# Row sums of three groups in one stretch on TensorE, in place of two, in a DLRM tower

## The chip, the cores and the metric

The kernel runs on one core of a Trainium2 chip. The metric is the device time of one execution in microseconds (us). Three runs of the kernel before took 442.12, 442.14 and 442.55 us; the median is 442.14.

## What is computed

For 1024 rows, 32 embedding vectors of 64 floats are looked up in 32 tables. Every pair of fields (496 of them) gives one number, `pij[b, p] = sum over e, d of p[b, e] * kernel[d, p, e] * q[b, d]`. The 496 numbers go through a linear layer to 256 values; these and 16 dense features go through two ReLU layers (512 and 256 wide) and a last one of width 1. All in float32.

## The kernel before

The batch is cut into four *pieces* of 256 columns. In a piece, 64 *steps* cover all pairs of fields. A step is eight matmul records of line 833 (four matmuls, each of which runs as two) with the array cut into two tiles of 64x128: the moving fields are `pairs_sb`, the stationary ones the loaded `kernels`. It fills one of three *bank pairs* in PSUM (`BANK_PAIRS = 3`). VectorE (DVE) then multiplies the bank pair with the second fields (lines 618, 624, 628 and 630) and writes `products` in SBUF, in one of six group buffers. This frees the bank pair: before PE fills a bank pair, it waits until the fill three before has been used (`wait_bank_pair`, line 650).

Two steps are a *group*; a piece has 32 groups, 28 of "quads" and four of "inners". The products of a group are summed over partitions on PE with a selector of ones, into a PSUM bank, with the array cut into four tiles of 128x32 (line 735 for quads, 16 records; line 750 for inners, 12 records). In pieces 1 and 2 every fourth quads group is *folded* first: DVE adds its second half to its first (line 579), and the sums need only 8 records. From group 98 on (in piece 3) GpSimd (POOL) folds all quads groups (line 479), once its gathers are issued.

The groups are summed in *batches*: `reduce(b)` (line 756) waits for the products, then sums all groups of the batch. `REDUCE_AFTER` gives the step after which a batch is summed: its last step plus 3, or plus 4 or 6 where a group in it is folded by DVE or POOL (`LAGS`). So the instructions of PE are a fixed order of runs of steps and reduces. A batch has two groups, so there are 16 in a piece, 64 in all.

```
LAGS = {None: 3, "dve": 4, "pool": 6}
BATCHES = [(piece, (g, g + 1)) for piece in range(PIECES) for g in range(0, GROUPS, 2)]
```

DVE waits for `batch_reduced` before it writes a group buffer again (line 608). A fold of DVE is issued after the first step of the next group (line 636), in DVE's order.

*Takes* bring new fields in: GpSimd gathers rows of the tables (line 472, 16 cells), PE transposes them into a bank pair (line 709), ScalarE (ACT) copies them to `pairs_sb` (line 496), and SyncE (SP) moves them by DMA to `quads_sb` (line 438), in the same queue as the loads of the kernels (line 381), which run eight loads of two steps ahead. In pieces 1 to 3 a take has four pairs and stands right ahead of a reduce; which one is counted back in the list of reduces (`TAKE_LEAD`), so the place of a take follows from the batches.

The sums of three *tiles* of eight quads groups use the same PSUM bank one after another; ACT copies the bank (line 506) when the batch that ends a tile is summed. The tower's layers (lines 783, 794, 806) stand at the end; the first half of layer 1 is ahead of the last reduces.

Of the kernel before, what the change touches and what calls it, by code (L numbers as in the profile page):

```python
# [29 lines left out]
PIECES = BATCH // WIDTH  # L30
# [24 lines left out]
GROUPS = len(GROUP_ORDER)  # L55
# [54 lines left out]
FOLDS = {engine: [group for group, by in FOLDED_BY.items() if by == engine] for engine in ("dve", "pool")}  # L110


LAGS = {None: 3, "dve": 4, "pool": 6}
BATCHES = [(piece, (g, g + 1)) for piece in range(PIECES) for g in range(0, GROUPS, 2)]
BATCH_END = [GROUP_END[piece, groups[-1]] for piece, groups in BATCHES]
REDUCE_AFTER = {}
_after = 0
for _b, (_piece, _groups) in enumerate(BATCHES):
    _after = max(_after, BATCH_END[_b] + max(LAGS[FOLDED_BY.get((_piece, g))] for g in _groups))
    REDUCE_AFTER.setdefault(min(_after, len(STEPS) - 1), []).append(_b)  # L120
# [9 lines left out]

def batch_that_frees(piece, g):
    old = GROUPS * piece + g - GROUP_BUFFERS
    return old // 2 if old >= 0 else None


def last_group_of_tile(piece, tile):

    if tile == ROW_TILES - 1:
        g = GROUPS - 1
    else:  # L140
        g = GROUP_ORDER.index(("quads", POSITIONS * (tile + 1) - 1))
    return GROUPS // 2 * piece + g // 2


def step_pairs(k):
# [99 lines left out]
def dlrm_tower(nc, ids, ids_t, one_hot_row, tables, kernel_stream, w_rows, w_top1, b_rec, b_top1,  # L245
# [5 lines left out]
    with ExitStack() as ctx:  # L251
# [230 lines left out]
        def _(act):  # L482
# [21 lines left out]
            def copy_sums(piece, tile):  # L504
                act.wait_ge(batch_reduced, last_group_of_tile(piece, tile) + 1)
                nc.scalar.activation(sums[:, tile, columns_of(piece)], sums_bank(tile), ACT.Copy  # L506
                                     ).then_inc(sums_copied, 1)
# [16 lines left out]
            for k in range(len(STEPS)):  # L524
                for take in TAKES_BEFORE_STEP.get(k, []) + TAKES_BEFORE_SUMS.get(k, []):
                    copy_take(take)
                for b in REDUCE_AFTER.get(k, []):
                    for tile in range(ROW_TILES - 1):
                        if b == last_group_of_tile(BATCHES[b][0], tile):
                            copy_sums(BATCHES[b][0], tile)  # L530

# [36 lines left out]
        def _(dve):  # L568
            def add_last_sums(piece):
                cols = columns_of(piece)  # L570
                dve.wait_ge(dense_loaded, 16 * 4)
                dve.wait_ge(batch_reduced, last_group_of_tile(piece, ROW_TILES - 1) + 1)
                nc.vector.tensor_tensor(sums[:, ROW_TILES - 1, cols], sums_bank(ROW_TILES - 1),  # L573
                                        sums[:, ROW_TILES - 1, cols], ALU.add).then_inc(last_sums_added, 1)
# [25 lines left out]
            for k, (piece, g, i, units) in enumerate(STEPS):  # L600
# [5 lines left out]
                if i == 0 and batch_that_frees(piece, g) is not None:  # L606

                    dve.wait_ge(batch_reduced, batch_that_frees(piece, g) + 1)
# [28 lines left out]
                for b in REDUCE_AFTER.get(k, []):  # L637
                    if b == last_group_of_tile(BATCHES[b][0], ROW_TILES - 1):
                        add_last_sums(BATCHES[b][0])

# [290 lines left out]
```

## Time and profile before

| | |
|---|---|
| median of 3 runs | 442.14 us |
| the profiled execution | 442.76 us, its span 440.7 us |
| PE busy | 422.5 us, 96% of the span |
| DVE busy | 324.8 us, 74% |
| POOL busy | 308.3 us, 70% |
| ACT busy | 38.3 us, 9% |
| steps on PE (line 833) | 2048 records, 247.4 us |
| row sums on PE (lines 735 and 750) | 1456 and 192 records, 91.0 and 14.3 us |

The profile is one execution. "Busy" is the time in which an engine had an instruction under way; a matmul's end is modelled, so starts are safer to read than ends. A timeline merges neighbouring instructions of one line into a row: start, length, count. The time from the start of one PE row to the start of the next is what that run or reduce took.

### The profile page before, as it was taken

Reading aid. Unit: us, or ns where it says so; the run is one execution under the profiler, and the core shown is the slowest. Engines: PE = TensorE matmul, PEld = TensorE weight load, DVE = VectorE, ACT = ScalarE, POOL = GpSimd, SP = SyncE. Lnnn points to the kernel's source line nnn. Section 1 sums busy time; section 2 is a strip of 40 time slices with the busy share of each in tenths; the row PEclk is TensorE's granted clock in tenths of the full one; section 3 lists DMA queues with packets and bytes.
Section 4 is the critical chain, followed back from the end, with each engine's and each line's share of the span. In section 5 each row is a group of like instructions: output and inputs, shape, how many; then the busy total and the mean of one; then the engine's idle time right before and its main releaser. Section 6 shows DMA issues by size and latency. Waiting matters only on the chain.

```text
span 440.7 us, 9477 instructions
## 1 busy us (share of the span) xinstructions
PE 422.5 (96%) x4038; PEld 282.5 (64%) x4038; DVE 324.8 (74%) x319; ACT 38.3 (9%) x67; POOL 308.3 (70%) x283
## 2 busy tenths in 40 slices
PE   0989999999999899999999999999999999999997
PEld 0456677676777676776767667676777777654442
DVE  0517877778789889898897989999899989970000
ACT  1121011010000000000100010101000100001213
POOL 4777777777777777777777777777789999940000
PEclk9979999999999999999999999999999999999999
DMA  6253664344455454644553556454554353000000
GB/s 175 80 137 100 192 161 116 100 123 123 114 142 168 137 146 123 168 123 129 160 166 108 155 137 165 123 165 124 148 167 120 114 149 101 21 1 1 1 0 0
DMA packets 37255, 51.64 MB, mean 117 GB/s; under 512 B 8584, under 2 KB 16002, under 8 KB 37214
## 3 DMA queue, kind: packets, MB, share of 16 engines
q1 hardware_dynamic: 28356, 41.93, 31.6%
q0 software_dynamic: 8064, 8.27, 9.8%
q10 hardware_dynamic: 794, 0.84, 0.7%
q8 instruction: 32, 0.52, 0.5%
q14 instruction: 9, 0.07, 0.1%
HBM read 44.46 MB, written 0.00 MB: 101 GB/s over the span
## 4 chain that ended last, share of the span: by engine, by line
PE 89%; DVE 5%; issue 2%; DMA 2%; SPq 1%; ACT 1%; DVEq 0%; ACTq 0%
PE banks L833 50%; PE row_sums L735 19%; PE banks L783 6%; PE banks L709 4%; PE banks L794 3%; PE row_sums L750 3%; PE banks L683 2%; DVE products L618 2%; DMA quads_sb<-in_w_rows 2%; PE banks L694 1%; DVE products L630 1%; PE banks L718 1%; DVE products L624 1%; DVE products L579 1%; SPq L438 1%
## 5 line engine op out<-in xcount | busy, mean ns | idle before, releaser
L472 POOL DMA_INDIRECT gathered<-in_tbl,ids_sb x252 | 245.1, 973 | 81.5 <-issue 72.3
L618 DVE TENSOR_TENSOR products<-banks,quads_sb 128x1024 f32<-128x1024 f32 x224 | 260.1, 1216 | 47.0 <-PE banks L833 33.9
L833 PE MATMUL banks<-pairs_sb,kernels 64*128 64x256 f32 x2048 | 247.4, 388 | 2.6 <-ACT pairs_sb L496 1.4
L833 PEld LDWEIGHTS banks<-pairs_sb,kernels 64*128 64x128 f32 x2048 | 191.1, 188 | 56.4 <-issue 27.3
L735 PE MATMUL row_sums<-products,quad_selector 128*32 128x256 f32 x1456 | 91.0, 383 | 0.0
L479 POOL TENSOR_TENSOR products<-products 128x1024 f32<-128x1024 f32 x27 | 63.0, 2366 | 7.4 <-DVE products L618 7.2
L735 PEld LDWEIGHTS row_sums<-products,quad_selector 128*32 128x32 f32 x1456 | 41.1, 109 | 39.3 <-DVE products L618 10.6
L496 ACT ACTIVATE pairs_sb<-banks 128x256 f32<-128x256 f32 (+1 forms) x28 | 18.4, 659 | 181.6 <-PE banks L709 156.3
L783 PE MATMUL banks<-sums,w_head 128*128 128x512 f32 x64 | 27.9, 594 | 0.0
L643 DVE COPY quads_sb<-banks 1x128 f32<-1x128 f32 x2 | 0.6, 288 | 29.4 <-PE banks L806 29.4
L709 PE MATMUL banks<-identity_sb,gathered 128*128 128x128 f32 x126 | 20.0, 287 | 2.2 <-DVE products L618 1.1
L783 PEld LDWEIGHTS banks<-sums,w_head 128*128 128x128 f32 x64 | 12.1, 190 | 15.2 <-issue 15.2
L709 PEld LDWEIGHTS banks<-identity_sb,gathered 128*128 128x128 f32 x126 | 13.5, 142 | 12.5 <-issue 5.1
L683 PE MATMUL banks<-quads_sb 128*128 128x512 f32 x16 | 10.4, 808 | 10.3 <-DMA quads_sb<-in_w_rows 10.3
L624 DVE TENSOR_TENSOR products<-banks,pairs_sb 128x1024 f32<-128x1024 f32 x16 | 19.4, 1213 | 0.0
L579 DVE TENSOR_TENSOR products<-products 128x1024 f32<-128x1024 f32 x15 | 18.2, 1215 | 0.0
L506 ACT ACTIVATE sums<-row_sums 128x256 f32<-128x256 f32 x12 | 4.6, 384 | 156.1 <-PE row_sums L735 156.1
L750 PE MATMUL row_sums<-products,pair_selector 128*32 128x256 f32 x192 | 14.3, 381 | 0.0
L628 DVE TENSOR_TENSOR products<-banks,pairs_sb 64x512 f32<-64x512 f32 x16 | 11.1, 695 | 4.2 <-PE banks L833 3.8
L683 PEld LDWEIGHTS banks<-quads_sb 128*128 128x128 f32 x16 | 4.0, 260 | 15.2 <-DMA quads_sb<-in_w_rows 10.3
L584 DVE TENSOR_SCALAR products<-products,one_hot_row_sb 125x256 f32<-125x256 int32 x16 | 5.1, 391 | 10.5 <-DMA one_hot_row_sb<-in_one_hot_row 10.5
L573 DVE TENSOR_TENSOR sums<-row_sums,sums 128x256 f32<-128x256 f32 x4 | 1.7, 420 | 13.8 <-PE row_sums L735 13.8
(36 smaller groups left out, 75.5 us busy)
## 6 DMA issues: line engine op xcount, KB each, us to landing
kernels<-in_kernel_stream SPq DMA_DIRECT2D x128, 256.0 KB
quads_sb<-pairs_sb SPq DMA_DIRECT2D x96, 64.0 KB
gathered<-in_tbl,ids_sb POOLq DMA_INDIRECT x252, 2.9
quads_sb<-in_w_top SPq DMA_DIRECT2D x1, 512.0 KB, 6.8
quads_sb<-in_w_rows SPq DMA_DIRECT2D x1, 512.0 KB, 8.6
w_top_sb<-in_w_top SPq DMA_DIRECT2D x1, 512.0 KB
products<-in_tbl ACTq DMA_DIRECT2D x2, 250.0 KB
quads_sb<-pairs_sb SPq DMA_DIRECT2D x8, 32.0 KB
```

The source lines that it names most:

```text
L472: nc.gpsimd.indirect_dma_start(gathered[:, cell // 2, t, cell % 2, EMB * odd:EMB * (odd + 1)], None, tables[field], bass.IndirectOffsetOnA ...
L479: nc.gpsimd.tensor_tensor(first, first, second, ALU.add).then_inc(group_folded["pool"], 1)
L496: nc.scalar.activation(pairs_sb[:, home, pairs[0]:pairs[-1] + 1, :], flat_bank_pair(FILL_OF_TAKE[k])[:, 0:count * WIDTH].rearrange("p (m w ...
L579: nc.vector.tensor_tensor(first, first, second, ALU.add).then_inc(group_folded["dve"], 1)
L618: nc.vector.tensor_tensor(quad_products(piece, g)[:, :, i, :, :], inner[:, :, :, :], second.to_broadcast([P, 2, 2, WIDTH]), ALU.mult).then ...
L624: nc.vector.tensor_tensor(made, inner[:, :, :, :], second.to_broadcast([P, 2, 2, WIDTH]), ALU.mult).then_inc(product_ready, 1)
L683: last = matmul(bank_pair(fill)[:, i, :], w_rows_sb[:, part, P * tile:P * (tile + 1)], w_top1_sb[:, part, :], start=part == 0, stop=part == 1)
L709: last = nc.tensor.transpose(flat_bank_pair(fill)[:, at:at + P], gathered[:, cell // 2, t, cell % 2, :], identity_sb[:, :])
L735: last = matmul(sums_bank(tile)[32 * s:32 * s + 32, :], columns, quad_tile(piece, g, part, s), start=tile < ROW_TILES - 1 and position == ...
L750: last = matmul(sums_bank(ROW_TILES - 1)[32 * s:32 * s + 32, :], pair_selector[:, 30 - row:62 - row], inner_products(piece, g, step - GROU ...
L783: last = matmul(bank_pair(fill)[:, i, :], w_head[:, tile, P * t:P * (t + 1)], sums[:, tile, half_columns(half)], start=tile == 0, stop=til ...
L833: last = matmul(bank_pair(FILL_OF_STEP[k])[:, chunk, WIDTH * i:WIDTH * (i + 1)], kernels[rows, load % KERNEL_SLOTS, at:at + P], pairs_sb[r ...
```

## The change

Batches are given by their first groups. A tile of sums allows two batches of three groups and one of two, so that a batch still ends where a tile ends. There are 12 batches in a piece, 48 in all. Two functions that counted batches by halving now look them up. Nothing else is edited; `REDUCE_AFTER`, the places of the takes and the order of SP's moves are computed from the batches, and move with them.

```diff
 LAGS = {None: 3, "dve": 4, "pool": 6}
-BATCHES = [(piece, (g, g + 1)) for piece in range(PIECES) for g in range(0, GROUPS, 2)]
+BATCH_STARTS = (0, 3, 6, 8, 10, 13, 16, 18, 21, 24, 26, 29, GROUPS)
+BATCHES = [(piece, tuple(range(g, end))) for piece in range(PIECES) for g, end in zip(BATCH_STARTS, BATCH_STARTS[1:])]
+BATCH_OF_GROUP = {(piece, g): b for b, (piece, groups) in enumerate(BATCHES) for g in groups}
...
 def batch_that_frees(piece, g):
     old = GROUPS * piece + g - GROUP_BUFFERS
-    return old // 2 if old >= 0 else None
+    return BATCH_OF_GROUP[old // GROUPS, old % GROUPS] if old >= 0 else None
...
-    return GROUPS // 2 * piece + g // 2
+    return BATCH_OF_GROUP[piece, g]
```

## Rows read from the trace of the kernel before

**Rows 1.** The page's part 1: busy us, share and instructions of each engine.

```profile
PE 422.5 (96%) x4038; PEld 282.5 (64%) x4038; DVE 324.8 (74%) x319; ACT 38.3 (9%) x67; POOL 308.3 (70%) x283
```

**Rows 2.** Timeline of PE, piece 3: start us, us, instructions, count, idle before.

```profile
352.73 3.73 PE L833 MATMUL banks<-pairs_sb,kernels 64*128 64x256 f32 x32
356.38 1.07 PE L735 MATMUL row_sums<-products,quad_selector 128*32 128x256 f32 x16
```

**Rows 3.** Timeline of PE, piece 1, its second tile of sums.

```profile
164.02 4.87 PE L833 MATMUL banks<-pairs_sb,kernels 64*128 64x256 f32 x40
168.82 1.50 PE L735 MATMUL row_sums<-products,quad_selector 128*32 128x256 f32 x24
170.25 2.86 PE L833 MATMUL banks<-pairs_sb,kernels 64*128 64x256 f32 x24
173.04 1.09 PE L709 MATMUL banks<-identity_sb,gathered 128*128 128x128 f32 x8
174.06 1.93 PE L735 MATMUL row_sums<-products,quad_selector 128*32 128x256 f32 x32
175.93 4.73 PE L833 MATMUL banks<-pairs_sb,kernels 64*128 64x256 f32 x40
180.59 1.50 PE L735 MATMUL row_sums<-products,quad_selector 128*32 128x256 f32 x24
```

**Rows 4.** Timeline of DVE in the same stretch.

```profile
165.35 5.74 DVE L618 TENSOR_TENSOR products<-banks,quads_sb 128x1024 f32<-128x1024 f32 x5
171.49 3.49 DVE L618 TENSOR_TENSOR products<-banks,quads_sb 128x1024 f32<-128x1024 f32 x3 [0.40 <-issue]
174.89 1.22 DVE L579 TENSOR_TENSOR products<-products 128x1024 f32<-128x1024 f32 x1
177.11 5.75 DVE L618 TENSOR_TENSOR products<-banks,quads_sb 128x1024 f32<-128x1024 f32 x5 [1.00 <-PE banks L833]
183.26 3.49 DVE L618 TENSOR_TENSOR products<-banks,quads_sb 128x1024 f32<-128x1024 f32 x3 [0.40 <-issue]
```

**Rows 5.** Timeline of PE: a reduce with one quads and one inners group.

```profile
156.64 1.07 PE L735 MATMUL row_sums<-products,quad_selector 128*32 128x256 f32 x16
157.52 1.05 PE L750 MATMUL row_sums<-products,pair_selector 128*32 128x256 f32 x12
158.50 0.70 PE L833 MATMUL banks<-pairs_sb,kernels 64*128 64x256 f32 x4
```

**Rows 6.** Waits of DVE, 141.8 to 320.5 us: us in total, times, longest.

```profile
DVE products L618 <- issue: 10.8, 13, 1.5
DVE products L618 <- PE banks L833: 7.6, 7, 2.1
```

**Rows 7.** Waits of DVE in piece 0, 36 to 128 us.

```profile
DVE products L618 <- PE banks L833: 18.8, 16, 1.8
```

**Rows 8.** Timeline of PE at the end of the steps.

```profile
384.31 1.07 PE L735 MATMUL row_sums<-products,quad_selector 128*32 128x256 f32 x16
...
393.62 14.00 PE L783 MATMUL banks<-sums,w_head 128*128 128x512 f32 x32
407.55 1.07 PE L735 MATMUL row_sums<-products,quad_selector 128*32 128x256 f32 x16
408.55 0.70 PE L794 MATMUL banks<-pairs_sb,w_top_sb 128*128 128x512 f32 x1
```

**Rows 9.** Timeline of SP, one move of a take's quads.

```profile
204.46 5.71 SPq L438 DMA_DIRECT2D quads_sb<-pairs_sb  x8
```

**Rows 10.** Timeline of POOL: a gather, and the first folds.

```profile
306.06 0.95 POOL L472 DMA_INDIRECT gathered<-in_tbl,ids_sb  x1 [0.30 <-issue]
...
327.12 18.68 POOL L479 TENSOR_TENSOR products<-products 128x1024 f32<-128x1024 f32 x8
```

**Rows 11.** Gathers: us from issue to landing, over all 252.

```profile
DMA to landing us min/median/max: 2.3/2.9/3.9
```

**Rows 12.** Timeline of PE: the run of steps 188 to 190.

```profile
308.70 2.86 PE L833 MATMUL banks<-pairs_sb,kernels 64*128 64x256 f32 x24
```

## The prediction

> **What bounds the kernel now.** I read busy times first, then the timelines of PE and DVE side by side, then DVE's waits by piece. PE is busy 96% of the span [rows 1], so one expects any time taken off PE to come off the kernel. The timelines give the prices on PE. Four steps take 356.38 - 352.73 = 3.65 us [rows 2], three take 173.04 - 170.25 = 2.79 [rows 3]: a step is 0.86, and a run of steps has 0.20 on top. A reduce of two groups takes 1.00 with both folded (407.55 to 408.55, [rows 8]), 1.43 with one folded (168.82 to 170.25) and 1.87 with none [rows 3]: 0.43 for a folded group, 0.86 for another one, and 0.14 on top. A quads and an inners group together take 158.50 - 156.64 = 1.86 [rows 5], so a lone inners group costs 0.86 too. Each excursion from steps to sums and back thus costs 0.20 + 0.14 = 0.34 us without its sums.
>
> The Trainium skill says in "TensorEngine Tiling (Array Packing)", Key Properties, that changing the tiling mode drains TensorE. The rows agree that there is such a price, 0.34 us here; by that rule alone the change gains 17 such prices, 5.8 us.
>
> DVE is the second bound. Its steps follow each other at (5.74 - 3.49) / 2 = 1.13 us [rows 4], slower than PE's 0.86. With only three bank pairs PE can't run away from it. A run of five steps takes 168.82 - 164.02 = 4.80 us [rows 3] where 5 x 0.86 + 0.20 would be 4.5: its last steps wait for DVE. I call such a run held. When a reduce follows, DVE lives on what is in the bank pairs: it runs dry 0.40 ahead of 171.49, at 171.09, which is 2.27 us after the reduce began at 168.82; at the next such place, 182.86 - 180.59 = 2.27 again [rows 3, 4]. It gets a new step 1.24 us after PE resumes (171.49 - 170.25). So after a held run DVE idles for
>
> reduce + take + 1.24 - 2.27 us.
>
> With 1.43 this is 0.40, which both rows show. After a short run of three steps less is left: 176.11 - 174.06 = 2.05 after a take of 1.02, so 3.07 from the take's start, of which 1.13 is a fold that falls into the gap [rows 3, 4].
>
> "Perfetto Trace Analysis" of the Trainium skill, Optimization Strategy, says that the same gap repeated on an engine can mean too little PSUM for the next tile. The two gaps of 0.40 are of that kind, and by it they grow with the reduce that the three bank pairs must bridge.
>
> **The change part by part.** The sums are the same; only their grouping moves.
>
> *Switches.* 64 reduces become 48, and the last two of piece 3 stand together after layer 1's first half: 17 excursions fewer, 17 x 0.34 = 5.8 us of PE. This is a gain only where PE sets the pace.
>
> *Pieces 1 and 2.* The runs between reduces become 6, 3, 4, 7, 6, 3, 7, 6, 3, 7, 5 and 7 steps long. In a run of six, PE's fifth step, which refills the bank pair of the second, would start 4 x 0.86 + 0.10 = 3.5 after the run began (half of the 0.20 stands at its front, as I read it), while DVE ends the second step at 1.24 + 1.13 + 1.22 = 3.6: held from there, and DVE sets the pace. So I count DVE's idle time, as its work doesn't change. A reduce of three with one folded is 0.14 + 0.43 + 2 x 0.86 = 2.30; DVE idles 2.30 + 1.24 - 2.27 = 1.27. Each piece has six such: the batches that start at groups 0, 10, 13, 18, 21 and 26, 7.6 us. The batch at group 3 has a fold among what is left to DVE: 1.27 - 1.13 = 0.14. The one at 29, with none folded (2.73), has a fold in its gap: 2.73 + 1.24 - 2.27 - 1.13 = 0.57 at most; DVE also adds the last sums there (line 573), and I take 0.2. The batch at 6, two groups after a short run: 1.87 + 1.24 - 1.94 = 1.2. Those at 8, 16 and 24 have a fold in the gap, and cost nothing, as now. That is 9.1 a piece, 18.2 in two, and nine takes of 1.02 in gaps, 9.2: together 27.4 us. Now DVE idles 10.8 + 7.6 = 18.4 there [rows 6] (the profile names PE for 7.6 and no releaser for 10.8, but in the timelines PE is in a take or a reduce at such a gap). The difference is +9.0 us.
> Why so much: now six of a piece's seven folds stand beside a reduce and fill its gap. After the change four do; those of groups 14 and 22 come in the middle of a run. And the reduces without such a fold, now 1.43, become 2.30.
>
> *Piece 0.* No group is folded: a reduce of three is 2.73. Where the run is held, six steps and a reduce take 6 x 1.13 + (2.73 + 1.24 - 2.27) = 8.5, now one and a half times 3.65 + 1.87, 8.3. Held at all seven places this is +1.6; held at none, 4 x 0.34 = -1.35. DVE idles 18.8 us for PE's steps now [rows 7], so PE still sets much of the pace; I take +0.3.
>
> *Piece 3.* A reduce of three folded groups is 1.44, DVE idles 0.41, and the period is 6 x 1.13 + 0.41 = 7.2 against 1.5 x (3.65 + 1.00) = 7.0 now [rows 2, 8]: +0.23 at five places, 1.15. The first batch (a folded, an inners and another folded group, 1.87) idles DVE 0.84 by the formula, where its two groups now, 1.43, give 0.40: +0.45. At the end, from the reduce at 384.31 to layer 1 at 393.62 [rows 8], 9.31, two reduces leave, and six steps stand in one run. PE's last step waits until DVE has done what is in hand and three steps more, 2.27 + 3 x 1.13 = 5.7, and takes 0.86 + 0.20: 6.8, so -2.5. Behind layer 1 the reduce of 1.00 (407.55 to 408.55) becomes four folded groups, two inners and one switch, 1.73 + 1.73 + 0.14 = 3.6: +2.6. Together, 1.15 + 0.45 + 0.1 = +1.7.
>
> *What else moves.* Takes move up to eight steps ahead, with their copies on ACT (busy 9%, [rows 1]) and their eight DMAs on SP, 5.7 us [rows 9], past up to two loads of kernels. The loads run 16 steps ahead, 16 x 1.13 = 18 us, which hides 5.7; without that cover PE would wait up to 5.7 at each of 12 takes. Gathers: the fourth pair of the take that moves from step 194 to 189 is issued at 306.06 [rows 10] and lands 2.9 later [rows 11], at 309.0; PE, if late as I say, comes there after 312. No wait. POOL's folds begin at 327.12 and come 2.34 apart [rows 10]; PE is late for them too. A group buffer is freed up to two steps later; PE sums its batch ahead of the very step whose fill DVE awaits, so the wait on the fill covers it; behind it on DVE would queue the step's product and a fold. All at nothing.
>
> *Sum.* 0.3 + 9.0 + 1.7 = +11.0 us. The profiled execution took 442.76 (its span, 440.7, and 2.1 around it), which becomes 453.8. It lies 0.6 above the median of the runs, 442.14, so 453.1 there.
>
> *Bounds.* The trace has no reduce of three groups and no run of six steps. The unknown is what is left to DVE when such a reduce begins. At most three full pairs, 3 x 1.13 = 3.4: then 12 of the gaps shrink by 1.13, 13.6 us, and the time is 439.5. At least the 1.94 of a short run: 12 x 0.33 = 4 us more, 457. I take 2.27, as the run of five steps is the nearest row and is held as well.
>
> **The rivals.**
>
> *PE sets the pace after all (faster).* Place: the long reduces of pieces 1 and 2; price: 0.34 a switch. It decides if DVE has 3.4 us in hand when a reduce begins. For it: PE's 96% busy. It would give 442.1 - 5.8 = 436.3, less what the gathers take back: at step 189 PE has by then saved 12 x 0.34 and not yet summed two groups (1.3), so it stands there at 310.5 (308.70 and two steps, [rows 12]) - 5.4 = 305.1, comes to the fourth pair near 306 and waits until 309.0; part of that is lost for good. About 438. Against it: the two gaps of 0.40, which 3.4 in hand would not leave. This is the outcome that the Trainium skill's rule on mode switches ("TensorEngine Tiling (Array Packing)", Key Properties) leads one to expect.
>
> *Only the lost covers cost (slower, less).* Two folds a piece lose their gap, 2 x 2 x 1.13 = 4.5 us; everywhere else longer gaps and saved switches cancel. 446.7. For it: pieces 0 and 3 come out near zero. Against it: the formula met both rows.
>
> *DVE has less in hand (slower, more).* If a take or a fold ahead of the reduce leaves only 1.94, it is 457. For it: takes use a bank pair as well. Against it: the held run refills all three.
>
> **How the numbers follow.** My forecast, with its own range of 449 to 457, has 0.77; PE's pace 0.08; the lost covers 0.08; less in hand 0.07. The range of 446 to 458 leaves out the first rival and the ends of the others. A change under 0.2%, 0.9 us, can't be told from none. Faster 0.08, within it 0.02, slower 0.90.
>
> **What would show it.** Right: gaps on DVE of about 1.27 after reduces of 2.3 us (2.3 with a take), DVE's idle time in pieces 1 and 2 near 27 us (now 18.4), runs of six steps that take 6 us or more in place of 5.4, no idle time of PE on gathers or folds. Wrong: gaps that stay at 0.4, runs of six at 5.4, or a take that waits for a gather. If piece 0 or 3 moves by over 2 us, the sum is wrong there.

## The result, and the profile after

The changed kernel takes 452.62 us (median of 4 runs, 452.38 to 454.33) beside 442.13 for the kernel before in the same series (441.27 to 442.55): a ratio of 1.0242, 95% interval 1.0216 to 1.0268. It is slower by 10.5 us. The profiled execution took 452.72, its span 450.7.

All lines of the code move by three (618 is 621, 735 is 738, 833 is 836, 709 is 712, 579 is 582). The page of the changed kernel, part 1:

```profile
PE 425.6 (94%) x4038; PEld 283.3 (63%) x4038; DVE 323.6 (72%) x319; ACT 38.3 (9%) x67; POOL 304.2 (68%) x283
```

The same 4038 matmuls and 319 DVE instructions as in [rows 1]; 17 trips from steps to sums and back are gone, and yet PE is busy 3 us longer. The busy time of PE shows little of its waits, as a held step counts as busy; its idle time grows too, from 440.7 - 422.5 = 18.2 to 450.7 - 425.6 = 25.1. The totals don't say why the kernel is slower.

The start of each run of steps on PE divides the span. From start to start, profiled execution against profiled execution:

| stretch | before, us | after, us | difference | forecast |
|---|---|---|---|---|
| start to step 4 | 36.11 | 33.23 | -2.9 | 0 |
| piece 0, step 4 to 67 | 98.52 | 101.03 | +2.5 | +0.3 |
| pieces 1 and 2, step 67 to 195 | 184.83 | 193.1 | +8.3 | +9.0 |
| piece 3 and layer 1, to layer 2 | 89.09 | 91.1 | +2.0 | +1.7 |

The first row isn't the change's. In the windows of the trace (window, us, busy time of PE, PEld, DVE, ACT and POOL with instruction counts, granted clock, DMA share, GB/s), the kernel before and then the changed one:

```profile
28.00:32.00 4.00, 3.53 (x16) 2.32 (x14) 1.22 (x1) 0.87 (x2) 3.07 (x4) 0.50 0.35 101
```

```profile
28.00:32.00 4.00, 3.53 (x30) 2.96 (x30) 2.52 (x3) 0.87 (x2) 3.08 (x4) 1.00 0.37 106
```

The eighth column is the granted clock: 0.50, the level of 1.2 GHz, where the changed kernel has 1.00. PE has 16 matmuls in this window where the changed kernel has 30. The profiled execution before had this spell, the one after had not. Two kernels of the experiments below show that it doesn't come from the batches: the one with moved folds, which has the batches of the change, had it too (0.50 in this window, step 4 at 36.28), and the one with the change at the ends alone had not (33.12). So between these two executions the stretches behind step 4 grow by 12.8 us, and a luckier start hides 2.9 of it: 12.8 - 2.9 = 9.9, and they differ by 452.72 - 442.76 = 9.96.

At an equal start the loss is smaller than 12.8. The mean granted clock is known of each execution; the one profiled before has 0.991, the one after 1.000. In the series of the experiments, six executions of the kernel before at 0.999 or 1.000 have a median of 442.07 us, and eight at 0.991 or 0.992 one of 442.73. If the spell is what lowers that mean, a start 2.9 us earlier gains this kernel only 0.7 at the end. The changed kernel took 452.38 to 452.72 at 1.000, which is 10.4 above 442.07; its one execution at 0.992 took 454.33. No execution of the kernel before at 1.000 has a trace, so where it loses the other 2.2 us isn't shown.

Piece 1, the second tile of sums, on PE (start us, us, instructions, count, idle before), answering to [rows 3]:

```profile
164.17 7.14 PE L836 MATMUL banks<-pairs_sb,kernels 64*128 64x256 f32 x56
171.30 1.09 PE L712 MATMUL banks<-identity_sb,gathered 128*128 128x128 f32 x8
172.33 2.37 PE L738 MATMUL row_sums<-products,quad_selector 128*32 128x256 f32 x40
174.62 3.72 PE L836 MATMUL banks<-pairs_sb,kernels 64*128 64x256 f32 x32
179.50 2.17 PE L836 MATMUL banks<-pairs_sb,kernels 64*128 64x256 f32 x16 [1.15 <-DVE products L621]
181.60 2.37 PE L738 MATMUL row_sums<-products,quad_selector 128*32 128x256 f32 x40
183.90 2.86 PE L836 MATMUL banks<-pairs_sb,kernels 64*128 64x256 f32 x24
```

and on DVE, answering to [rows 4]:

```profile
165.51 8.00 DVE L621 TENSOR_TENSOR products<-banks,quads_sb 128x1024 f32<-128x1024 f32 x7
175.86 1.23 DVE L621 TENSOR_TENSOR products<-banks,quads_sb 128x1024 f32<-128x1024 f32 x1 [2.35 <-issue]
177.00 1.21 DVE L582 TENSOR_TENSOR products<-products 128x1024 f32<-128x1024 f32 x1
178.13 5.74 DVE L621 TENSOR_TENSOR products<-banks,quads_sb 128x1024 f32<-128x1024 f32 x5
185.13 2.36 DVE L621 TENSOR_TENSOR products<-banks,quads_sb 128x1024 f32<-128x1024 f32 x2 [1.26 <-issue]
```

The gap of 0.40 of [rows 4] is now 1.26 where a reduce of 2.30 (181.60 to 183.90) stands alone, and 2.35 where a take of 1.03 stands ahead of it. And the fold at 177.00, which lay in a gap before, is now inside a run: PE's fifth step waits 1.15 for the product behind it, and six steps take 181.60 - 174.62 = 6.98 where six at PE's own pace are 6 x 0.86 + 0.20 = 5.4.

The waits of DVE in pieces 1 and 2 (140.3 to 328.4 us; in total, times, longest), answering to [rows 6]:

```profile
DVE products L621 <- issue: 22.3, 13, 2.3
DVE products L621 <- PE banks L836: 5.0, 5, 1.1
DVE products L631 <- PE banks L836: 0.2, 1, 0.2
```

27.5 us in place of 18.4. DVE's instructions there are the same, so these 9.1 us are the loss of pieces 1 and 2, within 0.8 us. PE waits nowhere for a gather's landing or for a fold of POOL.

### The profile page after: what moved, and what is told of

It reads as the page before. It is cut to its first block, busy times and chain, and to the rows that moved or that the text cites. A ratio compares the mean times of both kernels' runs of the same rounds, so it can differ in the third digit from the quotient of the medians.

```text
span 450.7 us, 9469 instructions
## 1 busy us (share of the span) xinstructions
PE 425.6 (94%) x4038; PEld 283.3 (63%) x4038; DVE 323.6 (72%) x319; ACT 38.3 (9%) x67; POOL 304.2 (68%) x283
## 4 chain that ended last, share of the span: by engine, by line
PE 89%; DVE 6%; issue 3%; DMA 2%; ACT 0%; SPq 0%; DVEq 0%
PE banks L836 50%; PE row_sums L738 19%; PE banks L786 6%; PE banks L712 4%; DVE products L621 3%; PE banks L797 3%; PE row_sums L753 3%; PE banks L686 2%; DMA quads_sb<-in_w_rows 2%; DVE products L627 1%; DVE products L633 1%; PE banks L697 1%; PE banks L721 1%; DVE products L631 0%; PE row_sums L677 0%
## 5 line engine op out<-in xcount | busy, mean ns | idle before, releaser
L475 POOL DMA_INDIRECT gathered<-in_tbl,ids_sb x252 | 240.9, 956 | 81.2 <-issue 69.5
L836 PE MATMUL banks<-pairs_sb,kernels 64*128 64x256 f32 x2048 | 251.2, 389 | 9.9 <-DVE products L621 5.5
L738 PE MATMUL row_sums<-products,quad_selector 128*32 128x256 f32 x1456 | 92.0, 382 | 0.0
L738 PEld LDWEIGHTS row_sums<-products,quad_selector 128*32 128x32 f32 x1456 | 43.9, 109 | 36.9 <-issue 7.4
L499 ACT ACTIVATE pairs_sb<-banks 128x256 f32<-128x256 f32 (+1 forms) x28 | 18.4, 658 | 258.4 <-PE banks L712 233.1
L753 PE MATMUL row_sums<-products,pair_selector 128*32 128x256 f32 x192 | 16.1, 381 | 0.0
L587 DVE TENSOR_SCALAR products<-products,one_hot_row_sb 125x256 f32<-125x256 int32 x16 | 4.9, 382 | 10.4 <-DMA one_hot_row_sb<-in_one_hot_row 10.4
```

The costliest lines, as they stand in the source:

```text
L475: nc.gpsimd.indirect_dma_start(gathered[:, cell // 2, t, cell % 2, EMB * odd:EMB * (odd + 1)], None, tables[field], bass.IndirectOffsetOnA ...
L499: nc.scalar.activation(pairs_sb[:, home, pairs[0]:pairs[-1] + 1, :], flat_bank_pair(FILL_OF_TAKE[k])[:, 0:count * WIDTH].rearrange("p (m w ...
L738: last = matmul(sums_bank(tile)[32 * s:32 * s + 32, :], columns, quad_tile(piece, g, part, s), start=tile < ROW_TILES - 1 and position == ...
L753: last = matmul(sums_bank(ROW_TILES - 1)[32 * s:32 * s + 32, :], pair_selector[:, 30 - row:62 - row], inner_products(piece, g, step - GROU ...
L836: last = matmul(bank_pair(FILL_OF_STEP[k])[:, chunk, WIDTH * i:WIDTH * (i + 1)], kernels[rows, load % KERNEL_SLOTS, at:at + P], pairs_sb[r ...
```

## The experiments

The theory: DVE sets the pace, and a run of steps leaves it only three bank pairs of work (2.27 us from the reduce's start). A longer reduce lets it run dry for longer, and two folds a piece lose the gap that hid them. The rivals: the loss sits elsewhere (at the two ends, or in moved takes, moves and gathers), or only the lost covers cost.

### Three groups in the middle pieces alone, and at the ends alone

```diff
-BATCHES = [(piece, tuple(range(g, end))) for piece in range(PIECES) for g, end in zip(BATCH_STARTS, BATCH_STARTS[1:])]
+PAIR_STARTS = tuple(range(0, GROUPS + 1, 2))
+STARTS = [BATCH_STARTS if piece in (1, 2) else PAIR_STARTS for piece in range(PIECES)]
+BATCHES = [(piece, tuple(range(g, end))) for piece in range(PIECES) for g, end in zip(STARTS[piece], STARTS[piece][1:])]
```

> Batches of three groups in pieces 1 and 2 alone, of two in pieces 0 and 3. My theory: after a run that DVE's pace has held, DVE has 2.27 us of work in hand when a reduce begins, and idles for reduce + take + 1.24 - 2.27; a reduce of 2.30 in place of 1.43 costs 0.87 more each time, and two folds a piece lose the gap that hid them. Pieces 1 and 2 carry nearly the whole loss: 449 to 451.5 us, against 442.1 before and 452.6 with the whole change. Rival, only the lost covers cost (4 x 1.13): 446.7. Rival, the loss lies in the other pieces: 442 to 444.

For the ends the tuple is `(0, 3)`.

> Batches of three groups in pieces 0 and 3 alone. My theory: in piece 0 seven held runs at +0.23 each, 1.6 at most; in piece 3 five at +0.23 and 0.45 for the first batch; at the end two reduces move behind layer 1 for about nothing. Together 2 to 4 us: 444 to 446. Rival, only lost covers cost: there are none here, 442. Rival, the loss lies in these pieces: 447 or more.

Middle: 448.72 us beside 442.49 before (ratio 1.0132, 1.0103 to 1.0161), a hair under its range. Ends: 445.69 (1.0076, 1.0055 to 1.0098), inside. The losses, 6.2 and 3.2, make 9.4 of the 10.5. By stretches of their traces: with the middle alone, pieces 1 and 2 take 192.8 (+8.0), and piece 0 (98.28) and piece 3 (89.07) are as before. With the ends alone piece 0 takes 101.04, the +2.5 of the whole change again, and pieces 1 and 2 184.84. So the parts don't act through each other there, and two thirds of the loss is in the middle. Piece 3 is the exception: 92.7, 1.6 more than in the whole change. On PE of the kernel with the ends alone (lines move by two more, 836 is 838 and 482, POOL's fold in the changed kernel, is 484):

```profile
322.30 6.70 PE L838 MATMUL banks<-pairs_sb,kernels 64*128 64x256 f32 x48 [0.46 <-DVE products L635]
...
331.23 0.64 PE L740 MATMUL row_sums<-products,quad_selector 128*32 128x256 f32 x8 [0.82 <-POOL products L484]
```

Without the delay of the middle PE comes here ahead of POOL's first folds and of DVE, and waits 1.28 us in all; in the whole change PE is late, and neither wait is there.

### The two folds put back into gaps

In pieces 1 and 2 the folds of groups 14 and 22 are issued one DVE step sooner by the group's own last step, so that they fall into the next reduce's gap:

```diff
+FOLDED_EARLY = [(piece, g) for piece in (1, 2) for g in (14, 22)]
...
-                if i == 0 and FOLDED_BY.get(before) == "dve":
+                if i == 0 and FOLDED_BY.get(before) == "dve" and before not in FOLDED_EARLY:
 
                     fold(*before)
+                if i == 1 and (piece, g) in FOLDED_EARLY:
+                    fold(piece, g)
```

> The whole change, but DVE folds groups 14 and 22 of pieces 1 and 2 right after their own last step, in place of one step later. These two steps are the last of a run, so four folds lie in a gap again. My theory: each gap there shrinks by 1.13, 452.6 - 4 x 1.13 = 448.1 us; the gap of 1.26 (2.35 with a take) ahead of the step after those reduces becomes about 0.1 (1.2). Rival, the place of a fold doesn't matter, as DVE must do it anyway: 452.6. Rival, lost covers are the whole loss: 442 to 443.

448.07 us (1.0124, 1.0106 to 1.0142): 4.5 less than the whole change, at the forecast value; in its trace pieces 1 and 2 take 188.6 in place of 193.1, 4.5 less as well. On DVE and then on PE of this kernel (621 is 622, 582 is 583, 836 is 839):

```profile
176.49 1.22 DVE L583 TENSOR_TENSOR products<-products 128x1024 f32<-128x1024 f32 x1
178.80 6.88 DVE L622 TENSOR_TENSOR products<-banks,quads_sb 128x1024 f32<-128x1024 f32 x6 [1.09 <-PE banks L839]
186.94 1.23 DVE L622 TENSOR_TENSOR products<-banks,quads_sb 128x1024 f32<-128x1024 f32 x1 [1.26 <-issue]
```

```profile
177.56 5.91 PE L839 MATMUL banks<-pairs_sb,kernels 64*128 64x256 f32 x48
183.41 2.37 PE L741 MATMUL row_sums<-products,quad_selector 128*32 128x256 f32 x40
```

The gap with the take shrinks from 2.35 to 1.09, since the fold stands in it, and six steps take 5.85 in place of 6.98. The gap without a fold stays at 1.26. So the lost covers are 4.5 us, and 5.6 us over the kernel before (442.49 in this series) stay: the rival that gave the lost covers alone falls.

### DVE's product on half its columns

To take DVE off the path, its quads product is made for one half of the columns alone (0.69 us in place of 1.22). The sums and folds read that half twice, so PE and POOL have the same work on other data. The same edit in the kernel before and in the changed one, with its lines on the product:

```diff
...
-                    second = quads_sb[:, home, n, :, :].unsqueeze(2)
-                    nc.vector.tensor_tensor(quad_products(piece, g)[:, :, i, :, :], inner[:, :, :, :],
-                                            second.to_broadcast([P, 2, 2, WIDTH]), ALU.mult
+                    second = quads_sb[:, home, n, 0:1, :].unsqueeze(2)
+                    nc.vector.tensor_tensor(quad_products(piece, g)[:, 0:1, i, :, :], inner[:, 0:1, :, :],
+                                            second.to_broadcast([P, 1, 2, WIDTH]), ALU.mult
...
```

Two groups at once:

> The kernel before with DVE's product of a quads step cut to one half of its columns (the sums read that half twice, so the numbers aren't the reference's; PE, POOL and the order are as before). DVE's step then takes about 0.7 us in place of 1.13, below PE's 0.86. PE sets the pace: some 3 us are won in pieces 1 and 2, but GpSimd's gathers still end near 327 us and its folds after them, which PE then waits for: 441 to 442.5. Rival: without that bound 438.

Three groups at once:

> The changed kernel with the same half products on DVE (again not the reference's numbers). My theory: with DVE faster than PE no run is held, DVE never falls behind, and the 10.5 us of loss are gone: within 1.5 us of the half products with batches of two, 440 to 443.5, where a gain of switches (4 to 6 us on PE) shows in the times of steps up to piece 2, and is given back at takes that wait for gathers and at sums that wait for POOL's folds. Rival, the loss doesn't come from DVE's pace but from the longer reduces or the places of the takes: 8 us or more above it. Rival, PE's pace is all that counts: 4 to 6 us below it.

441.74 (0.9975, 0.9961 to 0.9989) and 443.75 (1.0026, 1.001 to 1.0043). The first lies in its range, the second 0.25 above it. The 10.5 us between two groups and three become 2.0, which is 0.5 more than expected. On PE of the kernel with two groups, and then with three:

```profile
170.34 4.59 PE L833 MATMUL banks<-pairs_sb,kernels 64*128 64x256 f32 x40
174.86 1.50 PE L735 MATMUL row_sums<-products,quad_selector 128*32 128x256 f32 x24
```

```profile
88.00 5.45 PE L836 MATMUL banks<-pairs_sb,kernels 64*128 64x256 f32 x48
93.38 2.80 PE L738 MATMUL row_sums<-products,quad_selector 128*32 128x256 f32 x48
96.11 0.44 PE L712 MATMUL banks<-identity_sb,gathered 128*128 128x128 f32 x2
...
205.40 0.69 PE L712 MATMUL banks<-identity_sb,gathered 128*128 128x128 f32 x2 [4.79 <-DMA gathered<-in_tbl,ids_sb]
...
311.06 0.44 PE L712 MATMUL banks<-identity_sb,gathered 128*128 128x128 f32 x2 [3.73 <-DMA gathered<-in_tbl,ids_sb]
```

Runs of quads steps without a fold aren't held now: five steps take 4.52, six take 5.38, both at PE's 0.86 and 0.20. In piece 0 a run of six and its reduce then take 93.38 - 88.00 + 2.73 = 8.11, where 1.5 runs of four with theirs are 1.5 x 5.52 = 8.28: the 0.17 saved is half a switch of 0.34, as it should be.

From step 4 to step 118, where gathers hold PE up by 0.6 us at most, three groups take 176.7 us and two 170.3 with the whole product, and 166.1 and 167.1 with half of it: a loss of 6.4 becomes a gain of 1.0, less than the 7 x 0.34 = 2.4 of the seven reduces saved. The Trainium skill says that a change of the tiling mode drains TensorE ("TensorEngine Tiling (Array Packing)", Key Properties). The trace agrees that a switch has a price, but shows it only with DVE out of the way.

What the rest of the gain meets are gathers: PE waits 8.9 us for them in all with three groups, 0.6 with two, above all at the two takes shown. The kernel with two groups waits elsewhere, 6.8 us for POOL's folds:

```profile
PE row_sums L735 <- POOL products L479: 6.8, 2, 6.1
```

Such a wait costs more than it lasts, as TensorE's clock falls with it: behind the wait for folds the granted clock is 0.50 from 328.1 to 336.3 us, and four steps take 6.27 in place of 3.65; behind the wait of 4.79 for a gather it is 0.51 from 205.4 to 209.4. So behind DVE stands POOL, which issues the gathers and makes these folds. It holds up three groups in pieces 1 and 2 (193.1 us from step 67 to 195, where two groups take 179.8) and two groups in piece 3 (98.8 to layer 2, where three take 87.2). That the totals lie only 2.0 apart is thus in part chance; that DVE's pace carried the loss is shown by the runs and by the stretch to step 118. A DVE with half the columns to multiply gains 0.25%, and the moved takes, free in the change as made, cost as soon as PE is early.

### Two bank pairs in place of three

```diff
-BANK_PAIRS = 3
+BANK_PAIRS = 2
```

In the kernel before:

> The kernel before with two bank pairs in place of three. My theory: DVE has one step less in hand when a reduce begins, 1.14 in place of 2.27, so every gap of DVE grows by 1.13: 1.53 where it was 0.40. Some 58 reduces: 500 to 508 us. Rival, depth doesn't set the gaps: under 470.

In the changed one:

> The changed kernel with two bank pairs. My theory: gaps of 2.4 after reduces of 2.30 (now 1.26). A reduce left out costs the time that DVE then has no refilled queue to live on, 2.27 - 1.24 = 1.03 us with three pairs and 1.14 - 1.24 = -0.1 with two, so piece 0 is as long as with batches of two, within 0.5 us (with three pairs it grew by 1.5), and what is left is the lost covers, 4.5, and the end: 5 to 8 us above the two bank pairs with batches of two, where three pairs gave 10.5. Rival, depth has no part in the loss: 10 us or more.

514.12 us (1.1619, 1.1595 to 1.1642) and 521.45 (1.1784, 1.1761 to 1.1808). The three groups cost 7.3 more, within the 5 to 8; behind the start it is 8.6, as step 4 comes at 36.3 with three groups and at 37.6 with two. The base is 6 above its range. On DVE, two groups and then three:

```profile
197.53 2.35 DVE L618 TENSOR_TENSOR products<-banks,quads_sb 128x1024 f32<-128x1024 f32 x2 [1.33 <-PE banks L833]
200.12 1.23 DVE L618 TENSOR_TENSOR products<-banks,quads_sb 128x1024 f32<-128x1024 f32 x1 [0.24 <-issue]
...
204.03 6.15 DVE L618 TENSOR_TENSOR products<-banks,quads_sb 128x1024 f32<-128x1024 f32 x5 [1.55 <-PE banks L833]
```

```profile
202.18 1.23 DVE L621 TENSOR_TENSOR products<-banks,quads_sb 128x1024 f32<-128x1024 f32 x1 [3.48 <-issue]
...
212.78 2.36 DVE L621 TENSOR_TENSOR products<-banks,quads_sb 128x1024 f32<-128x1024 f32 x2 [2.19 <-PE banks L836]
```

The gap after a take and a reduce of three goes from 2.35 to 3.48, by the 1.13 of one DVE step that the missing pair held; the one without a take from 1.26 to 2.19, somewhat less than a step. With two groups the gap of 0.40 is 1.33, where I had 1.53. What is left to DVE at a reduce is thus set by the bank pairs. The base missed because I counted the gaps behind reduces alone. Inside runs, too, PE and DVE now wait for each other: gaps of 0.24 stand there, and in the row of five steps at 204.03 the starts are 1.14, 1.32, 1.27 and 1.19 apart, 1.23 in the mean in place of 1.13, with idle times of 0.11 and 0.04 that the timeline merges. A product takes 1.21 to 1.23 as before, so DVE is no slower; PE waits 0.46 for it at 205.31. In piece 0 steps 4 to 66 take 112.41 and 112.78: there the three groups cost 0.4, against 1.55 with three pairs.

"Perfetto Trace Analysis" of the Trainium skill, Optimization Strategy, says that a gap which repeats can mean that SBUF or PSUM lacks room for the next tile. The runs bear it out for PSUM: the same gaps grow by about one step for one pair fewer, and they grow by 0.86 for 0.87 more of reduce (0.40 to 1.26, with three pairs).

## Why the prediction was right, and where not

The predicted 453.1 lies 0.5 from 452.62. Step by step:

- **The held run and the formula.** Reduce + take + 1.24 - 2.27 gave gaps of 1.27 and 2.3; the trace has 1.26 and 2.35. DVE's idle time in pieces 1 and 2 was put at 27.4 us and is 27.5. Of the six runs of six in pieces 1 and 2, all with a fold inside, five take 6.98 to 7.05 and one 5.84; those of quads alone in pieces 0 and 3 take 5.84 to 5.88, held, but short of the 6 that I named. The bounds below (3.4 us left to DVE) and above (1.94) weren't needed. The loss of the stretch was put at 9.0 and is 8.3.
- **The lost covers.** Two a piece at 1.13 were 4.5 of it; putting the folds back gave 4.5.
- **Switches.** 5.8 us for 17 of them were counted as a gain only where PE sets the pace. That holds: only with DVE halved do they show, and then in part, 1.0 us up to step 118. The rival in which PE sets the pace is what the halved product builds, down to the take that waits for a gather (3.0 us worked out, 3.73 measured at 311.06). That rival had too little for the waits of the other takes, 8.9 us in all, so even with DVE out of the way no gain is left (443.75 beside 441.74).
- **Piece 0: the term that was mis-sized.** I took +0.3 between bounds of -1.35 and +1.6 (seven times 8.5 - 8.3 is 1.4, so the upper one was too high); it is +2.5, outside them, and over the 2 us that I gave as the sign of a wrong sum. Two things went wrong. I leaned to the side of PE's pace because DVE idles 18.8 us there [rows 7], but runs of six are held all the same. On PE of the changed kernel:

```profile
90.81 5.95 PE L836 MATMUL banks<-pairs_sb,kernels 64*128 64x256 f32 x48
96.69 2.80 PE L738 MATMUL row_sums<-products,quad_selector 128*32 128x256 f32 x48
99.42 0.44 PE L712 MATMUL banks<-identity_sb,gathered 128*128 128x128 f32 x2
```

  The run takes 5.88, and with its reduce 8.61, which is 0.33 more than one and a half of the old ones (8.28). Steps 4 to 66 lose 1.55. And the last batch, whose reduce stands behind step 66, I had counted neither here nor in piece 1. In the kernel before and then in the changed one that reduce goes from 1.86 to 2.71:

```profile
132.77 1.93 PE L735 MATMUL row_sums<-products,quad_selector 128*32 128x256 f32 x32
134.63 4.89 PE L833 MATMUL banks<-pairs_sb,kernels 64*128 64x256 f32 x40
```

```profile
131.55 0.84 PE L753 MATMUL row_sums<-products,pair_selector 128*32 128x256 f32 x10
...
134.26 6.08 PE L836 MATMUL banks<-pairs_sb,kernels 64*128 64x256 f32 x47
```

  1.55 + 0.85 = 2.4 of the 2.5.
- **Piece 3.** +2.0 for +1.7 between these two traces, from parts that missed both ways. On PE of the changed kernel, a period in the middle and the end, answering to [rows 2] and [rows 8]:

```profile
356.64 5.91 PE L836 MATMUL banks<-pairs_sb,kernels 64*128 64x256 f32 x48
362.48 1.50 PE L738 MATMUL row_sums<-products,quad_selector 128*32 128x256 f32 x24
363.91 5.91 PE L836 MATMUL banks<-pairs_sb,kernels 64*128 64x256 f32 x48
...
394.05 1.07 PE L738 MATMUL row_sums<-products,quad_selector 128*32 128x256 f32 x16
395.05 3.81 PE L836 MATMUL banks<-pairs_sb,kernels 64*128 64x256 f32 x32
399.24 2.17 PE L836 MATMUL banks<-pairs_sb,kernels 64*128 64x256 f32 x16 [0.38 <-DVE products L633]
401.45 13.97 PE L786 MATMUL banks<-sums,w_head 128*128 128x512 f32 x32
415.36 1.07 PE L738 MATMUL row_sums<-products,quad_selector 128*32 128x256 f32 x16
...
418.51 5.85 PE L797 MATMUL banks<-pairs_sb,w_top_sb 128*128 128x512 f32 x13
```

  The period is 7.27 (7.2 forecast, 7.0 before). From the last reduce to layer 1 it is 7.40 in place of 9.31, -1.9 where I had -2.5: the products that PE's last steps wait for are four of inners, which start 1.24 to 1.32 apart on DVE (from 393.90 to 399.02, 5.1 in all), where I had counted 1.13 each. Behind layer 1 the sums take 3.15 in place of 1.00, +2.15 where I had +2.6.
- **A row overlooked.** The prediction says that the trace of before has no run of six steps. It has one, in piece 3:

```profile
325.71 5.91 PE L833 MATMUL banks<-pairs_sb,kernels 64*128 64x256 f32 x48
331.55 1.07 PE L735 MATMUL row_sums<-products,quad_selector 128*32 128x256 f32 x16
```

  5.84, and not 5.4: the row that shows a run of six held, which would have made the forecast surer and the lean in piece 0 smaller.
- **The total.** +11.0 was forecast and the stretches of the two traces sum to +12.8; piece 0 missed by 2.2, and pieces 1 and 2 gave 0.7 of it back. At a clock of 1.000 in both kernels the loss is 10.4. If pieces 0 to 2 lose the same there, piece 3 adds nothing (10.4 - 2.5 - 8.3 = -0.4) where I had +1.7; the ends alone point that way, as PE waits in piece 3 once it is early, but no trace shows it. That the total comes within 0.5 is in part luck: a loss too small in piece 0 against gains elsewhere. The middle, with two thirds of the loss, came out by its mechanism.

## What to carry to other kernels

Before work that keeps a producer busy is put into fewer, longer blocks, count what its consumer has in hand when a block begins: where the consumer sets the pace, the time beyond that is lost (here 0.86 us of gap for 0.87 of longer reduce), and the switches saved pay nothing. The producer's busy share (96% here) doesn't decide that; a run of instructions that takes longer than its count by its own pitch does. And look at what stands beside each block: a block that is dropped may have been the cover of a fold.

## What was not expected of the hardware

In some executions TensorE is granted 0.50, the 1.2 GHz level, for some microseconds in the first 36 and in others 1.00 throughout, though PE had been busy 4.00 of 4.00 us in the window from 20 us on and 3.23 of 4.00 in the next, in both executions shown; what decides it is open. The clock fell with long waits of TensorE as well: in the wait of 6.08 us for POOL's fold, with two groups and half the products, and it stayed at 0.50 for 8 us behind it.
